# Mixture-of-experts slots in chunks of 3, 4 and 3 tiles, with written-out loops

### What does this kernel compute?

```python
x = x + 0.5 * ffn(layernorm(x))      # x: 4096 tokens of 256 floats
x = x + attn(layernorm(x))           # attention over 1024 fixed key and value rows
x = x + 0.5 * ffn(layernorm(x))

def ffn(x):                          # E = 8 experts, 2 per token, C = 1280 slots each
    buf = zeros(E, C + 1, 256).at[expert, slot].set(x of each kept choice)
    hid = einsum('ech,ehf->ecf', buf[:, :C], W_in)      # f = 1024
    a, g = split(hid, 2, axis=-1)
    hid = gelu(a) * g                                   # 512 wide
    out = einsum('ecf,efh->ech', hid, W_out)
    return (out gathered by (expert, slot) * gates).sum(over the 2 choices)
```

### What was edited?

Each expert's ten slot tiles are cut into three chunks of 3, 4 and 3 tiles, so that the first product streams 384 or 512 columns to a matmul. Slot rows are gathered two chunks ahead into three buffers. The two halves of the first product go to two banks of their own, the second product's two banks serve every chunk, and further counters signal the half-way points. The loops over expert pairs are written out on GpSimd, VectorE and ScalarE, and the indirect DMAs read their row numbers where they lie. The attention values are loaded and split behind the first expert stage and no longer within it.

```diff
-SW = 256
-SL = SW // P
+TILES = (3, 4, 3)
+OFF = (0, 3, 7)
+MAX_SL = max(TILES)
...
-IN_BUFS = 5
+AHEAD = 2
...
-CPE = CAP // SW
+CPE = len(TILES)
...
+SPLIT_STEPS = {2: 0, 4: 1, 6: 2, 8: 3}
...
         @block.gpsimd
...
                 def pair(i, last):
                     for q in range(PAIR):
                         b, j = divmod(q, CPE)
-                        if j == 0 and not (last and b == 1):
-                            copy_rows(cur_in, rows_in, 1 - b, i * 2 + (b + 1))
-                        if j == 1 and not (last and b == 1):
-                            copy_rows(cur_out, rows_out, 1 - b, i * 2 + (b + 1))
-                        if j == 2 and not (last and b == 1):
-                            copy_mask(1 - b, i * 2 + (b + 1))
-                        if not (last and q + 4 >= PAIR):
-                            pool.wait_ge(cur_ready, i * 6 + copies[0])
-                            pool.sem_inc(pool_step, 1)
-                            load_slots(q + 4)
+                        more = not (last and q + AHEAD >= PAIR)
+                        ahead = range(TILES[(q + AHEAD) % CPE])
                         if j == 0:
+                            if more:
+                                load_slots(i, q + AHEAD, ahead[:2])
                             all_stored_before(i, q)
-                            pool.sem_inc(pool_step, 1)
                             load_sums(i, q)
-                        if j < CPE - 1:
-                            if j:
-                                rows_free(i, q + 1)
-                                pool.sem_inc(pool_step, 1)
-                            load_sums(i, q + 1)
+                            if more:
+                                load_slots(i, q + AHEAD, ahead[2:])
+                        else:
+                            rows_free(i, q)
+                            load_sums(i, q)
+                            if more:
+                                load_slots(i, q + AHEAD, ahead)
                         pool.wait_ge(result_added, i * PAIR + (layer * LAYER_CHUNKS + q + 3))
-                        pool.sem_inc(pool_step, 1)
                         store_sums(i, q)
...
-                with pool.Fori(0, NPAIR - 1) as i:
+                for i in range(NPAIR - 1):
                     pair(i, False)
...
         @block.tensor
...
                 def front(i, s, last=False):
                     q, ft = divmod(s, FT)
...
                     if ft == 1 and not (last and q + 1 == PAIR):
                         slot_transposes(i, q + 1)
...
-                    for half in range(2):
+                    if done >= 2:
+                        pe.wait_ge(hid_done, done - 1)
+                    for half, ready in enumerate((first_half, first_done)):
                         f0 = half * F + ft * P
                         for n, (a, c) in enumerate(PRODUCTS):
                             for kt in range(KT):
-                                mm = nc.tensor.matmul(bank[s % 4][:, half * SW:(half + 1) * SW],
-                                                      w_in_hl[:, (q // CPE) % 2, a, kt, f0:f0 + P], xT[:, q % 2, c, kt, 0:SW],
+                                mm = nc.tensor.matmul(bank[2 * (s % 2) + half][:, 0:width(q)],
+                                                      w_in_hl[:, (q // CPE) % 2, a, kt, f0:f0 + P], xT_of(q, c)[:, kt, 0:width(q)],
                                                       start=(n == 0 and kt == 0), stop=(n == 2 and kt == KT - 1))
-                    mm.then_inc(first_done, 1)
+                        mm.then_inc(ready, 1)
...
         @block.vector
...
                 def slots_lo(i, q):
-                    dve.wait_ge(xT_hi, i * PAIR + (layer * LAYER_CHUNKS + q + 1))
-                    nc.vector.tensor_tensor(xT[:, q % 2, LO, :, 0:SW], TP[:].rearrange("p (k n) -> p k n", k=KT),
-                                            xT[:, q % 2, HI, :, 0:SW].bitcast(F32), ALU.subtract).then_inc(xT_ready, 1)
+                    for kt in range(KT):
+                        dve.wait_ge(xT_hi, KT * (i * PAIR + (layer * LAYER_CHUNKS + q)) + (kt + 1))
+                        nc.vector.tensor_tensor(xT_of(q, LO)[:, kt, 0:width(q)], (TP, RT)[kt][:, 0:width(q)],
+                                                xT_of(q, HI)[:, kt, 0:width(q)].bitcast(F32), ALU.subtract).then_inc(xT_ready, 1)
...
                 def back(i, s):
 
-                    for q in range(PAIR):
-                        if s == q * FT + (FT + 1 if q % CPE == 0 else FT - 1):
-                            add_result(i, q)
+                    q, ft = divmod(s, FT)
+                    if ft == FT - 1:
+                        add_result(i, q)
```

More of the change, by code:

```diff
@@ L37 @@
 STEPS = PAIR * FT
+SPLIT_STEPS = {2: 0, 4: 1, 6: 2, 8: 3}
+PAIR_SLOTS = 16 * sum(TILES)
 LAYER_STEPS = NPAIR * STEPS
@@ L109, in macaron_kernel @@
         choice_mask = sb("choice_mask", [P, ST_ALL, K])
[L110 to L114, removed]
+        slot_gate = sb("slot_gate", [P, 2, MAX_SL])
+        both_gates = sb("both_gates", [P, MAX_SL, K])
         ident = sb("ident", [P, P])
@@ L146, in macaron_kernel @@
         bank = [ctx.enter_context(nc.psum_tensor(f"bank{i}", [P, 512], F32)) for i in range(8)]
-        rows = slots[:, 0:IN_BUFS * SL * DR].rearrange("p (a d) -> p a d", d=DR)
-        io = slots[:, IN_BUFS * SL * DR:].rearrange("p (a d) -> p a d", d=D)
+        rows = slots[:, 0:ST_E * DR].rearrange("p (a d) -> p a d", d=DR)
+        io = slots[:, ST_E * DR:].rearrange("p (a d) -> p a d", d=D)
         marks_b = slots[:].bitcast(BF16)[:, 0:MARKS * MARK_COLS].rearrange("p (m n) -> p m n", m=MARKS)
@@ L164, in macaron_kernel @@
         keep = sq[:, 1, 3 * ST_ALL + 3 * T:3 * ST_ALL + 5 * T].rearrange("p (k t) -> p k t", k=K)
-        slot_in = [rows[:, SL * b:SL * (b + 1), :] for b in range(IN_BUFS)]
-        sum_rows = [io[:, SL * b:SL * (b + 1), :] for b in range(2)]
-        val_raw = (act[:, 2:ACTS, :].rearrange("p a (s d) -> p (a s) d", d=D), sqsum[:].rearrange("p a (s d) -> p (a s) d", d=D))
+        slot_in = [rows[:, OFF[j]:OFF[j] + TILES[j], :] for j in range(CPE)]
+        sum_rows = [io[:, MAX_SL * b:MAX_SL * (b + 1), :] for b in range(2)]
+        val_raw = w_raw[:, 0:ST * D].rearrange("p (s d) -> p s d", s=ST)
         w_flat = w_hl[:].rearrange("p b h n -> p (b h n)")
@@ L175, in macaron_kernel, with xT_of, m_of, width @@
         TP, RT = bank[6], bank[7]
+        val_flat = val[:].rearrange("p h s d -> p (h s d)")
+        def xT_of(q, h):
+            if q % 2 == 0:
+                return xT[:, h, :, :]
+            return val_flat[:, h * KT * CW:(h + 1) * KT * CW].rearrange("p (k n) -> p k n", k=KT)
+        def m_of(s, h):
+            return m_ring[:, s % 3, h, :] if s % 3 < 2 else val_flat[:, (2 * KT + h) * CW:(2 * KT + h + 1) * CW]
+        def width(q):
+            return TILES[q % CPE] * P
+        def rows_before(q):
+            return 16 * sum(TILES[p % CPE] for p in range(q % 2, q, 2))
         x_loaded = [sem(f"x_loaded{c}") for c in range(CH)]
@@ L203, in macaron_kernel @@
         w_hi, w_split = sem("w_hi"), sem("w_split")
-        slot_loaded = [sem(f"slot_loaded{b}") for b in range(IN_BUFS)]
+        slot_loaded = [sem(f"slot_loaded{j}") for j in range(CPE)]
         slot_stored = [sem(f"slot_stored{b}") for b in range(2)]
@@ L291, in add_gates @@
                     sp.wait_ge(xn_stored[b], 16 * (CH // XN + (layer * CH // 2 if b >= 2 else 0)))
-                for q in range(4):
-                    sp.wait_ge(slot_loaded[q], 32 * (layer * 2 * NPAIR + 1))
+                for q in range(AHEAD):
+                    sp.wait_ge(slot_loaded[q], 16 * TILES[q] * (layer * 2 * NPAIR + 1))
                 sp.dma_start(gates_v, half_gate[:]).then_inc(gates_added, 16)
@@ L382, in experts @@
             def experts(layer):
[L383 to L395, removed]
                 def load_first(q):
-                    for s in range(SL):
-                        n = q * SL + s
+                    for s in range(TILES[q]):
+                        n = OFF[q] + s
                         nc.gpsimd.indirect_dma_start(
@@ L403, in load_first, with load_slots @@
                             in_offset=bass.IndirectOffsetOnAxis(ap=rows_in[:, n:n + 1], axis=0)).then_inc(slot_loaded[q], 16)
-                def load_slots(q):
-                    for s in range(SL):
-                        n = q % CPE * SL + s
+                def load_slots(i, q, tiles):
+                    for s in tiles:
+                        col = (2 * i + q // CPE) * ST_E + OFF[q % CPE] + s
                         nc.gpsimd.indirect_dma_start(
-                            out=slot_in[q % IN_BUFS][:, s, :], out_offset=None, in_=xnorm,
-                            in_offset=bass.IndirectOffsetOnAxis(ap=cur_in[:, q // CPE % 2, n:n + 1], axis=0)).then_inc(slot_loaded[q % IN_BUFS], 16)
+                            out=slot_in[q % CPE][:, s, :], out_offset=None, in_=xnorm,
```

(142 more changed lines are left out.)

52 lines of the change are left out of this document (26 added, 26 removed).

### What did one profiled run look like?

One profiled execution on the slowest core, in us unless ns is written; L12 is line 12 of the kernel. 1 busy time (PEld: TensorE's weight loads), 2 busy tenths in 40 slices (PEclk: granted clock), 3 DMA queues, 4 the chain that ended last, 5 costly groups with the idle time before them and its releaser, 6 DMA issues. The chain is left out here.

```text
span 1101.5 us, 22318 instructions
## 1 busy us (share of the span) xinstructions
PE 1020.6 (93%) x7922; PEld 990.6 (90%) x7922; DVE 771.9 (70%) x2326; ACT 413.8 (38%) x830; POOL 665.8 (60%) x686
## 2 busy tenths in 40 slices
PE   5859999999999999599999999579999999999996
PEld 4848999999999999588999999479999999999996
DVE  7895877767777687455666655667768787777864
ACT  5623232222322222177777776322222222232221
POOL 5226767777776776444444444177777776777764
PEclk9858999999999999899999999679999999999999
DMA  8645333333333322331100111153343243432220
GB/s 268 203 137 123 115 112 108 114 109 107 107 109 112 97 70 77 125 125 37 41 27 33 40 39 39 58 119 118 116 110 97 90 134 108 118 97 75 59 67 23
DMA packets 73750, 106.42 MB, mean 97 GB/s; under 512 B 21918, under 2 KB 54690, under 8 KB 73584
## 3 DMA queue, kind: packets, MB, share of 16 engines
q0 software_dynamic: 23680, 56.62, 18.3%
q1 hardware_dynamic: 49968, 48.45, 13.9%
HBM read 81.98 MB, written 37.95 MB: 109 GB/s over the span
## 5 line engine op out<-in xcount | busy, mean ns | idle before, releaser
L623 PE MATMUL bank<-xT,w_hl 128*128 128x256 f32 x3840 | 521.2, 286 | 5.0 <-DVE xT L1105 5.0
L623 PEld LDWEIGHTS bank<-xT,w_hl 128*128 128x128 f32 x3840 | 484.9, 193 | 5.8 <-DVE xT L1105 5.8
L855 ACT ACTIVATE act<-bank 128x256 f32<-128x256 f32 x320 | 122.6, 383 | 530.2 <-PE bank L623 530.2
L636 PE MATMUL bank<-w_hl,m_ring 128*128 128x256 f32 x1920 | 283.6, 284 | 4.8 <-DVE m_ring L1138 4.8
L636 PEld LDWEIGHTS bank<-w_hl,m_ring 128*128 128x128 f32 x1920 | 253.0, 192 | 6.7 <-DVE m_ring L1138 6.2
L1134 DVE TENSOR_TENSOR act<-act,bank 128x256 f32<-128x256 f32 x320 | 133.6, 417 | 116.8 <-ACT act L855 110.5
L409 POOL DMA_INDIRECT slots<-normed_tokens,cur_in x144 | 146.7, 1019 | 66.2 <-issue 27.2
L1138 DVE TENSOR_TENSOR m_ring<-act,m_ring 128x256 fp32r<-128x256 f32 x320 | 137.1, 429 | 10.9
L535 POOL TENSOR_TENSOR sqsum<-sqsum,sq 128x512 f32<-128x512 f32 x56 | 74.2, 1325 | 107.7 <-ACT sq L927 107.6
L1136 DVE CAST m_ring<-act 128x256 fp32r<-128x256 f32 x320 | 103.6, 324 | 11.0
L434 POOL DMA_INDIRECT token_sums<-slots,cur_out x80 | 85.4, 1068 | 38.4 <-issue 24.0
(11 more groups left out here) (136 smaller groups left out, 979.2 us busy)
## 6 DMA issues: line engine op xcount, KB each, us to landing
normed_tokens<-xn SPq DMA_DIRECT2D x16, 516.0 KB, 3.6
w_raw<-in_L_ffn_W_in SPq DMA_DIRECT2D x32, 256.0 KB
w_raw<-in_L_ffn_W_in SPq DMA_DIRECT2D x16, 384.0 KB, 3.0
w_raw<-in_L_ffn_W_out SPq DMA_DIRECT2D x16, 384.0 KB
x<-in_L_attn_inputs SPq DMA_DIRECT2D x8, 512.0 KB, 8.5
out_x<-x SPq DMA_DIRECT2D x8, 512.0 KB, 2.9
x<-token_sums SPq DMA_DIRECT2D x7, 512.0 KB, 7.1
slots<-normed_tokens,cur_in POOLq DMA_INDIRECT x144
```

What stands on the lines that cost most here:

```text
L623: mm = nc.tensor.matmul(bank[s % 4][:, half * SW:(half + 1) * SW], w_in_hl[:, (q // CPE) % 2, a, kt, f0:f0 + P], xT[:, q % 2, c, kt, 0:SW] ...
L636: mm = nc.tensor.matmul(bank[4 + q % 2][:, sl * D:(sl + 1) * D], m_ring[:, s % 4, a, sl * P:(sl + 1) * P], w_out_hl[:, q // CPE, c, ft, :] ...
L855: nc.scalar.activation(m_act[:, s % 4, :], bank[s % 4][:, 0:SW], ACT.Gelu).then_inc(gelu_done, 1)
```

### How long did it take before?

| | |
|---|---|
| median of 3 runs | 1105.9 us (1101.24 to 1108.8) |
| profiled execution: its own time | 1103.28 us |
| profiled execution: its span | 1101.5 us |
| TensorE busy | 1020.6 us (93%) |
| VectorE busy | 771.9 us (70%) |
| GpSimd busy | 665.8 us (60%) |
| ScalarE busy | 413.8 us (38%) |
| TensorE in 200 to 300 us (experts, first layer) | 99.13 of 100 us, granted clock 1.00 |
| GpSimd in the same stretch | 70.83 of 100 us |
| TensorE in 800 to 1080 us (experts, second layer) | 277.62 of 280 us, granted clock 1.00 |

### Did it help?

Change in run time: +42.0%.

| | before | after |
|---|---|---|
| median | 1104.89 us (1101.24 to 1108.8, 4 runs) | 1568.28 us (1567.52 to 1569.24, 4 runs) |
| ratio, with 95% interval | | 1.4196 (1.4152 to 1.4241): slower |
| profiled span | 1101.5 us | 1565.7 us |
| TensorE instructions, busy | 7922, 1020.6 us | 6386, 1108.3 us |
| mean granted clock | 0.958 | 0.834 |

The page of the changed kernel: busy times, shares of the span and instruction counts; then TensorE's busy share and granted clock in 40 slices, in tenths; last TensorE's transposes of slot rows, with their busy time, the mean of one in ns, and the engine's idle time ahead of them.

A forecast was written before the change was run, and what follows sets the result against it. It took a ring of waits to bound the expert stages: 23.5 us a chunk against TensorE's 15.1 us, 42 times 8.4 us or about 353 us more, giving 1460 us, between 1370 and 1560.

The forecast's parts named there:

- the ring: Expert stages: closed chain of waits from one chunk's add to the next, 23.5 us against TensorE's 15.1 us a chunk.
- no buffer lets a chunk run ahead of the ring: Expert stages: rows of chunk q+2 wait behind the add of q-1, and no buffer lets a chunk get ahead.
- the change removes no DMA: GpSimd in the expert stages: an expert still has 30 indirect DMAs, each 1.31 us.
- 42 chunks pay for the ring: Expert stages: some 21 chunks of 24 in each layer pay 8.4 us each, about 353 us.
- TensorE's own work stays near 45.3 us an expert: Expert stages: wider matmuls move the same columns, so TensorE needs 15.1 us for each of three chunks.
- the dropped copies of row numbers lay in GpSimd's slack: GpSimd: dropped copies lie in its slack or are already in the sum of 23.5 us; no separate size.
- the length of the ring: Expert stages, add to add: DMAs, landing, transposes, front, VectorE's steps, low parts and adds, together 23.5 us a chunk.
- landing: Gathered slot rows: about 3.0 us, taken from the end of the last gather to the add in the kernel before.
- transposes: TensorE's transposes of the gathered rows, ahead of a front: about 0.6 us a chunk.
- front, to VectorE's first step: TensorE's front after the transposes: about 2.5 us a chunk, scaled from 1.60 us in the kernel before.
- low parts of the next rows: VectorE, after its three steps and ahead of the adds: 1.1 us a chunk.
- adds, to the start of the scatter: VectorE at the end of a turn: three or four adds at 0.44 us, 1.45 us a chunk.

### Why was the prediction right in its mechanism and short in its size?

The main cause of the outcome is a ring of waits. The change gathers a chunk's slot rows only two chunks ahead, in GpSimd's order behind the scatter of an earlier chunk's sums, which waits for VectorE's add. Each chunk then waits for a round trip through GpSimd, the DMA queues, TensorE and VectorE, 25.5 us a chunk where TensorE needs 15.1 us. With everything else of the change kept and the rows gathered as soon as their buffer has been read, three chunks ahead and ahead of the wait for the add (the ring is then open), the kernel took 1123.75 us instead of 1568.28 us; and the kernel before, given nothing but the shorter lead, went from about 1104 to 1642.23 us.

The prediction was 1460 us, 1370 to 1560, against 1104.89 us before and 1568.28 us measured. Step by step:

- The step that no buffer lets a chunk run ahead of the ring was right. In the changed kernel TensorE waited 135.1 us for slot rows between 180 and 620 us, and GpSimd 210.4 us for the add.
- The step that the change removes no DMA, and that each keeps GpSimd for 1.31 us, was right: ten DMAs a chunk took 13.0 us.
- The step that 42 chunks pay for the ring, 21 in each layer, held: 42 periods from scatter to scatter average 25.5 us.
- The step that TensorE's own work stays near 45.3 us an expert, since wider matmuls move the same columns, was close. Twelve matmuls of 512 columns take 2.75 us start to start, where twice the twelve of 256 took 2.88 us, about 5% less a column. With the ring open the two expert stages took 370.9 and 367.7 us against 367.9 and 368.1 us before: in 360 us of the first one TensorE waited 5.4 us for the second product's shared banks and 3.3 us for one late gather, which took that back.
- The step that the dropped copies of row numbers lay in GpSimd's slack fits, though no run takes it by itself: with the ring open and the copies gone, the stages were no shorter than before.
- The step that failed is the length of the ring, put at 23.5 us and measured at 25.5 us, and in it above all the front, put at 2.5 us by scaling a front at full clock and measured at 4.2 us. Over three chunks of one expert it measured, in us a chunk:

| term | predicted | measured |
|---|---|---|
| ten indirect DMAs | 13.1 | 13.0 |
| landing | 3.0 | 2.2 |
| transposes | 0.6 | 1.3 |
| front, to VectorE's first step | 2.5 | 4.2 |
| VectorE's three steps | 1.7 | 1.6 |
| low parts of the next rows | 1.1 | 1.0 |
| adds, to the start of the scatter | 1.45 | 2.2 |
| together | 23.5 | 25.5 |

The front and the transposes come right after TensorE has idled for 6.7 to 10.5 us, and then run at a granted clock of 0.50 to 0.64: 3.59 us for a front of 384 columns that takes 2.25 us a moment later. The prediction had named this as a reason for the upper end of its range and left it out of the sum. With the rows gathered ahead of the sums and nothing else moved, two of the three gaps shrank to about 2 us, the front behind them ran at a granted clock of 1.00, and the kernel took 1313.6 us. That is 255 us less, or 42 times 6.1 us, of which 4.4 us a chunk was GpSimd's time for the sums and 1.7 us the faster way from the last gather to the next scatter. The other miss is the start of the scatter, about 0.8 us after the add has ended, which the sum did not have. Landing was shorter than taken: from the end of the last gather to the transposes it was 2.42, 2.38 and 1.88 us. The 3.0 us came from a gather with others queued behind it; whether that is the reason was not tried. The Trainium skill (DMA: Bandwidth & Descriptors, Anatomy of one DMA) gives about 2.0 us plus bytes over 436 GB/s for a DMA issued from GpSimd, some 2.3 us as an estimate for a tile of 132 KB (128 rows of 258 floats). The trace agrees when the time is counted from the end of GpSimd's instruction; from its start to the transposes it is 2.83 to 3.36 us.
- Left out altogether were the ends of the stages. 42 periods, each 10.4 us longer than TensorE needs, are 438 us of the 464 us between the spans. A stage's last add now waits for sums whose gather stands behind the scatter of the chunk before, in the changed kernel as in the one with the ring open: TensorE's gap between the first stage and attention grew from 12.86 to 19.88 us, and the tail after the last matmul from 8.8 to 15.8 us, 14 us together. Of the remaining 12 us about 10 lie inside the expert stages, beside those 42 periods, and were not taken apart.

What written-out loops, wide chunks or shared banks are worth one by one was not tried; with the ring open, all of them together left the stages as long as before.

### What carries over to other kernels?

A prefetch's depth is not the number of buffers but the distance between its place in the issuing queue and its use: follow what the issue stands behind in program order. If a wait for the consumer's result stands there, the lead is a ring, and its period is the sum of all durations on it, however idle each engine is. Put the loads behind the wait that frees their buffer, and ahead of any wait for a later result; and when a forecast makes an engine idle, price what follows the gap at the clock seen after gaps.

### What did the runs show of the hardware?

TensorE's busy time grew from 1020.6 to 1108.3 us with a fifth fewer instructions, since so much of its work followed gaps: with the ring open the same number of instructions took 1012.3 us. Eight transposes took 1.97 us at a granted clock of 0.50, and 1.04 us with rows on time. So of the 445 us by which the two kernels differ, 96 us are slower work, and most of the rest is idling: TensorE waited for slot rows for 365.5 us in the one and 13.1 us in the other. The clock was low behind gaps of 6.07 to 10.49 us (0.50 in the transposes, 0.50 to 0.64 in the first front) and 1.00 behind gaps of 1.55 and 2.16 us. In between, with the kernel before and its lead cut to two chunks, the transposes behind gaps of 2.99 and 3.06 us ran at 1.00 and the fronts right after them at 0.59 and 0.54: there the clock fell only once TensorE was at work again. So shortening a wait paid more than the wait itself: gathering rows ahead of the sums gave 6.1 us a chunk for 4.4 us taken out of GpSimd's order.
